# A feed-forward layer folded into the last attention unit, a reordered first unit, and finer waits in layer 0

### What does this kernel compute?

```python
def layer0(x):                                   # x: [8, 128, 512]
    y = einsum('bsi,boi->bso', x, weight[adapter_ids])            # one 512x512 weight per batch
    logits = y @ gate_w.T                                         # 8 experts, top 2, softmax
    low = einsum('bsd,erd->ebsr', y, lora_A)                      # rank 16
    return x + y @ base_w.T + base_b + 2.0 * lora(low, lora_B, gate)

def layer1_attention(x1):                        # 32 query heads, 8 key/value heads of 128
    q, k, v = x1 @ Wq.T, x1 @ Wk.T, x1 @ Wv.T
    q, k = rope(rmsnorm(q), pos), rope(rmsnorm(k), pos)
    scores = q . concat(k_cache[pages], k) / sqrt(128)            # 512 cached + 128 own keys
    return softmax(masked scores) . concat(v_cache[pages], v) @ Wo.T

def layer1_ffn(y):
    q = y @ Wq_w.T; scores = q @ keys.T                           # 64 experts, top 16, softmax
    z = (y @ A_w.T).reshape(64, 8) * gate                         # rank 8 each
    return 2.0 * z @ B_w.T

x1 = x + layer0(x);  out = x1 + layer1_ffn(layer1_attention(x1))
```

### What was edited?

Layer 0: the constant and the base loads get semaphores of their own. VectorE no longer waits for all constants ahead of its first batch, but for the expert numbers at the first gate and for the other four in `masks`. The base weights are split in two halves, and TensorE's first base product waits for the high parts first and for the low parts ahead of its second pass; the LoRA low part is waited for only in step 1. SyncE asks for the weights of batch 3 (`next_w(3)`) ahead of the page table.

Unit 0: TensorE does the last low-rank product after the projection of k and v, the last x1 turn after the first turns of P, and waits for the last low part of x1T before the first PV product. VectorE does the last low part before the first maximum, the last x1 after the last bias, and the x1T low part after the second low part of P. ScalarE stores x1 after the four exponentials and x1T after the second high part of P, and waits for that store at the end of the unit.

Feed-forward: it becomes part of the attention block and uses tiles and PSUM banks of attention. The turns and inside products of batches 0 and 1 and the gate of batch 0 are put between the operations of the last unit; the rest follows, written out instead of looped. GpSimd's copies fall away. The load of x1 is issued before the last unit's transfers. Not shown below: the helper functions `result`, `turn_z`, `turn_q`, `key_scores`, the ScalarE helpers and `gated`, whose operations are those of before; only their tiles have other places (for the scores and the gate, parts of a weight buffer and of the bank of the inside product).

```diff
@@ -239,9 +241,9 @@
         sp.dma_start(ident[:, :], t["ident"]).then_inc(s_ident, 16)
         sp.dma_start(lg_raw, t["lgT"].rearrange("(k p) n -> p k n", p=128)).then_inc(s_low_w, 16)
         load_w(1)
-        sp.dma_start(iota8[:, :], rows(t["expert"], E0)).then_inc(s_const, 16)
+        sp.dma_start(iota8[:, :], rows(t["expert"], E0)).then_inc(s_iota, 16)
         sp.dma_start(base_raw[:, :, :], t["baseT"].rearrange("(k p) n -> p k n", p=128)).then_inc(s_base, 16)
-        sp.dma_start(lb_raw, t["loraBT"]).then_inc(s_base, 16)
+        sp.dma_start(lb_raw, t["loraBT"]).then_inc(s_lb, 16)
         sp.dma_start(bias, rows(t["base_b"], D)).then_inc(s_bias, 16)
         load_x(0, 0)
         sp.dma_start(keyno, t["keyno"].rearrange("(o n) -> o n", o=1).to_broadcast([B, L])).then_inc(s_const, 16)
@@ -265,11 +267,11 @@
             wait_alone(sp, s_tick_sp, (s_ws, b - 1))
             load_wg(b, slot)
+        next_w(3)
         sp.dma_start(keep["pages"][:, :], t["pages"].rearrange("(o b) p -> o (b p)", o=1)).then_inc(s_ids, 16)
         for j in range(NPP):
             sp.dma_start(pages[PR * j:PR * j + PR, :], t["pages_by_row"][j:j + 1, :].to_broadcast([PR, B])).then_inc(s_pages, 16)
         sp.dma_start(row_in[:, :], t["row_in"]).then_inc(s_pages, 16)
-        next_w(3)
         for n in range(2, B - 2):
             next_w(n + 2)
             next_x(n, n % 2)
@@ -354,6 +356,7 @@
             V.tensor_scalar(red[1], red[1], PI_SAFE, -PI_SAFE, ALU.min, ALU.max).then_inc(s_red, 1)
         def masks():
+            dve.wait_ge(s_const, 4 * 16)
             link(V.tensor_copy(seq_c[:, :], seq_ci[:, :]))
             dve.wait_ge(s_trig, 2)
             V.tensor_scalar(mask[:, 0:L], keyno, seq_c[:, 0:1], NEG, ALU.is_ge, ALU.mult).then_inc(s_mask, 1)
@@ -384,6 +387,8 @@
             dve.wait_ge(s_exp, n + 1)
             V.tensor_scalar(den[:, :], ex[:, :], 1.0, 0.5, ALU.add, ALU.mult).then_inc(s_gate, 1)
             dve.wait_ge(s_gate, 8 * n + 4)
+            if n == 0:
+                dve.wait_ge(s_iota, 16)
             V.tensor_scalar(wb, iota8[:, :], i8f[:, 1:2], ex[:, 0:1], ALU.is_equal, ALU.mult).then_inc(s_gate, 1)
             dve.wait_ge(s_gate, 8 * n + 5)
             V.reciprocal(pr[:, :], den[:, :]).then_inc(s_gate, 1)
@@ -422,9 +427,11 @@
             y_parts(n)
             if n == 0:
-                dve.wait_ge(s_whi, 2)
-                V.tensor_tensor(base_lo, base_raw[:, :, :], base_hi.bitcast(F32), ALU.subtract).then_inc(s_wlo, 1)
-                dve.wait_ge(s_whi, 3)
+                for half in range(2):
+                    part = slice(HK2 * half, HK2 * (half + 1))
+                    dve.wait_ge(s_whi, 2 + half)
+                    V.tensor_tensor(base_lo[:, part], base_raw[:, part], base_hi[:, part].bitcast(F32), ALU.subtract).then_inc(s_wlo, 1)
+                dve.wait_ge(s_whi, 4)
                 V.tensor_tensor(lb_lo, lb_raw, lb_hi.bitcast(F32), ALU.subtract).then_inc(s_wlo, 1)
             if n > 0:
                 low_parts(n - 1)
@@ -443,7 +450,6 @@
         dve.wait_ge(s_whi, 1)
         V.tensor_tensor(lg_lo, lg_raw, lg_hi.bitcast(F32), ALU.subtract).then_inc(s_wlo, 1)
         quarter_on()
-        dve.wait_ge(s_const, 5 * 16)
         schedule(step)
         rotate_k()
         finish_k()
@@ -492,8 +498,10 @@
                 x1T_hi(n - 2)
             y_hi(n)
             if n == 0:
-                act.wait_ge(s_base, 32)
-                A.activation(base_hi, base_raw[:, :, :], ACT.Copy).then_inc(s_whi, 1)
+                act.wait_ge(s_base, 16)
+                A.activation(base_hi[:, 0:HK2], base_raw[:, 0:HK2], ACT.Copy).then_inc(s_whi, 1)
+                A.activation(base_hi[:, HK2:KT], base_raw[:, HK2:KT], ACT.Copy).then_inc(s_whi, 1)
+                act.wait_ge(s_lb, 16)
                 A.activation(lb_hi, lb_raw, ACT.Copy).then_inc(s_whi, 1)
                 act.wait_ge(s_red, 2)
                 A.activation(trig[1], red[1], ACT.Sin).then_inc(s_trig, 1)
@@ -521,23 +529,21 @@
         schedule(step)
         x1T_hi(B - 2)
-        def last_x1():
-            store_x1(B - 1)
+        def last_x1T():
             x1T_hi(B - 1)
-        def last_store():
             store_x1T(B - 1)
-            act.wait_ge(s_stT, 16 * B)
-        return (lambda: store_x1T(B - 2)), (lambda: low_parts(B - 1)), last_x1, last_store
+        return (lambda: store_x1T(B - 2)), (lambda: low_parts(B - 1)), (lambda: store_x1(B - 1)), last_x1T
     def tensor(pe, project_kv, project_q):
         PE = nc.tensor
-        def product(out, pairs, start=True, stop=True):
+        def product(out, pairs, start=True, stop=True, second=None):
             terms = [(a[i], w[j]) for i, j in ((0, 0), (0, 1), (1, 0)) for a, w in pairs]
             for m, (a, w) in enumerate(terms):
+                if second is not None and m == len(pairs):
+                    pe.wait_ge(*second)
                 mm = PE.matmul(out, a, w, start=start and m == 0, stop=stop and m == len(terms) - 1)
             return mm
@@ -584,11 +590,13 @@
             product(p_lg[:, 0:NLG], [((yT_hi[:, k, :], yT_lo[:, k, :]), (lg_hi[:, k, :], lg_lo[:, k, :]))
                                      for k in range(KT)]).then_inc(s_lg, 1)
             if n == 0:
-                pe.wait_ge(s_wlo, 3)
+                pe.wait_ge(s_whi, 3)
             else:
+                if n == 1:
+                    pe.wait_ge(s_wlo, 4)
                 low_out(n - 1, 1 - slot)
             product(p_r[slot][:, :], [((yT_hi[:, k, :], yT_lo[:, k, :]), (base_hi[:, k, :], base_lo[:, k, :]))
-                                      for k in range(KT)], stop=False).then_inc(s_base_mm, 1)
+                                      for k in range(KT)], stop=False, second=(s_wlo, 3) if n == 0 else None).then_inc(s_base_mm, 1)
             if n > 0:
                 x1_turn(n - 1)
             if n == B - 2:
@@ -600,7 +608,7 @@
         adapter(0)
         pe.wait_ge(s_ident, 16)
         schedule(step)
-        return (lambda: low_turn(B - 1)), (lambda: low_out(B - 1, 1)), (lambda: x1_turn(B - 1))
+        return (lambda: low_turn(B - 1)), (lambda: low_out(B - 1, 1)), (lambda: x1_turn(B - 1)), (lambda: pe.wait_ge(s_xtlo, B))
     def base_read(pool):
...
+def layer1_ffn(nc, ctx, t, dram, keep, out, junk, bank, b_kv, b_q, b_y, b_o, s_ya, s_klo, s_vs):
...
+    a_w, b_w = parts(0, NZ + RD), parts(KT * (NZ + RD), D)
+    keysT = sb("keysT", [RD, NE])
+    xT = keep["xT"]
...
+    assert (B - 1) * CH + KT * 128 <= WCOLS
+    x1 = keep["rope"][:, :, :, :, :].rearrange("p b a c d -> p b (a c d)")
+    res = [(keep["base_raw"] if b < KT else keep["raw"])[:, b % KT] for b in range(B)]
+    def turned(a):
+        return a.rearrange("p (k n) -> p k n", k=KT)
+    p_y = [turned(b_y[:, :])] + [turned(bank[1][:, 0:512])] * (B - 1)
+    p_z = [[b_kv[:, :], b_q[:, :]], [bank[0][:, 0:512], bank[0][:, 512:1024]]]
+    p_qT = [p_z[slot][0][0:RD, 256:384] for slot in range(2)]
+    p_s = [p_z[slot][0][:, 384:384 + NE] for slot in range(2)]
+    p_zT = turned(bank[1][:, 512:1024])
+    p_o = b_o[:, :]
+    s_tick_sp, s_tick_dve, s_tick_pool = sem("f_tick_sp"), sem("f_tick_dve"), sem("f_tick_pool")
+    s_in = sem("f_in")
+    s_x1 = sem("f_x1")
+    s_yT = sem("f_yT")
+    s_yhi, s_ylo = sem("f_yhi"), sem("f_ylo")
+    s_z = sem("f_z")
...
+    def sync(sp):
+        def loads():
+            sp.dma_start(keysT[:, :], t["keysT"]).then_inc(s_in, 16)
+            sp.wait_ge(keep["s_st"], 16 * B)
+            sp.dma_start(x1, dram["x1"].rearrange("b p n -> p b n")).then_inc(s_x1, 16)
+        def stores():
+            for n in range(B):
+                sp.wait_ge(s_res, n + 1)
+                sp.dma_start(out[n:n + 1].rearrange("o p n -> (o p) n"), res[n]).then_inc(s_out, 16)
+            sp.wait_ge(s_out, 16 * B)
+        return loads, stores
+    def tensor(pe):
+        PE = nc.tensor
+        def turn_y(n):
+            pe.wait_ge(s_ya, (HK - 1) * B + n + 2)
+            for k in range(KT):
+                mm = PE.transpose(p_y[n][:, k], yacc[:, n, 128 * k:128 * k + 128], ident[:, :])
+            mm.then_inc(s_yT, 1)
+        def inside(n):
+            slot = n % 2
+            if n == 0:
+                pe.wait_ge(keep["s_ws"], UNITS + B - 1)
+            pe.wait_ge(s_ylo, n + 1)
+            terms = [(i, j, k) for i, j in PASSES for k in range(KT)]
+            for m, (i, j, k) in enumerate(terms):
+                for half, width in enumerate((HZ, HZ + RD)):
+                    mm = PE.matmul(p_z[slot][half][:, 0:width], yT[i][:, slot, k], a_w[j][:, k, HZ * half:HZ * half + width],
+                                   start=(m == 0), stop=(m == len(terms) - 1))
+            mm.then_inc(s_z, 1)
...
+        def rest():
+            for n in range(1, B):
+                if n > 1:
+                    inside(n)
+                if n < B - 1:
+                    turn_y(n + 1)
+                if n > 1:
+                    result(n - 2)
+                turn_q(n)
```

(138 more changed lines are left out.)

331 lines of the change are left out of this document (114 added, 217 removed).

### Where does the old version spend its time?

How to read it: one execution, slowest core, us unless ns; L and a number is a source line. 1 busy time by engine, 2 the same in 40 slices (tenths; PEclk the granted TensorE clock), 3 DMA queues, 4 the chain that set the end, 5 groups by cost and what they waited for, 6 DMA issues and landing times. The chain is left out here.

```text
span 1272.8 us, 32555 instructions
## 1 busy us (share of the span) xinstructions
PE 1235.2 (97%) x7142; PEld 1063.6 (84%) x7142; DVE 862.1 (68%) x2201; ACT 680.6 (53%) x1888; POOL 724.7 (57%) x811
## 2 busy tenths in 40 slices
PE   6996999999999999999999999999999999999797
PEld 3775888888888888888888888888888888888586
DVE  4564766777777666777676667767776677777365
ACT  3233655555566555555666555555665555556221
POOL 2344666666666666666666666666666666666100
PEclk8997999999999999999999999999999999999899
DMA  8953344333344443343433433333334433432111
GB/s 270 310 188 118 102 113 109 91 108 104 111 112 107 110 113 100 95 111 104 112 111 105 113 105 93 110 104 111 112 107 110 113 98 97 109 106 69 61 40 42
DMA packets 216634, 143.30 MB, mean 113 GB/s; under 512 B 163859, under 2 KB 177052, under 8 KB 216612
## 3 DMA queue, kind: packets, MB, share of 16 engines
q1 hardware_dynamic: 191332, 77.31, 24.4%
q10 hardware_dynamic: 20160, 48.96, 10.9%
q0 software_dynamic: 5120, 16.78, 4.7%
HBM read 134.43 MB, written 8.53 MB: 112 GB/s over the span
## 5 line engine op out<-in xcount | busy, mean ns | idle before, releaser
L930 ACT ACTIVATE P<-P,nb,rstd 128x640 f32<-128x640 f32 x256 | 235.3, 920 | 331.0 <-DVE nb L1026 324.7
L1020 DVE CUSTOM_DVE_ANT_0 P<-bank,mask 128x640 f32<-128x640 f32 x256 | 211.2, 825 | 124.4 <-PE bank L815 117.1
L910 ACT ACTIVATE pT_hi<-bank 128x512 fp32r<-128x512 f32 x320 | 179.6, 613 | 104.0 <-PE bank L834 103.9
L1002 DVE TENSOR_TENSOR pT_lo<-bank,pT_hi 128x512 fp32r<-128x512 f32 x320 | 201.8, 677 | 1.6 <-ACT pT_hi L910 1.6
L834 PEld LDWEIGHTS bank<-ident,P 128*128 128x128 f32 x1280 | 147.1, 141 | 38.8 <-ACT P L930 21.5
L834 PE MATMUL bank<-ident,P 128*128 128x128 f32 x1280 | 175.0, 276 | 3.3 <-ACT P L930 3.3
L1121 POOL TENSOR_TENSOR oT_lo<-oT,oT_hi 128x512 fp32r<-128x512 f32 x64 | 82.4, 1288 | 137.6 <-ACT oT_hi L914 137.6
L841 PE MATMUL b_o<-pT_hi,v_hi 128*128 128x512 f32 x320 | 138.8, 434 | 4.5 <-DVE pT_lo L1002 4.5
L793 PE MATMUL b_q<-wg_hi,xT 128*128 (+1 forms) x512 | 138.3, 392 | 0.0
L841 PE MATMUL b_o<-pT_lo,v_hi 128*128 128x512 f32 x320 | 126.7, 396 | 0.0
L841 PE MATMUL b_o<-pT_hi,v_lo 128*128 128x512 f32 x320 | 126.2, 394 | 0.0
(11 more groups left out here) (202 smaller groups left out, 2655.2 us busy)
## 6 DMA issues: line engine op xcount, KB each, us to landing
xT<-x1T_dram ACTq DMA_DIRECT2D x62, 512.0 KB, 4.3
wg_raw<-in_wg SPq DMA_DIRECT2D x71, 320.0 KB, 4.3
raw<-in_kT SPq DMA_DIRECT2D x1024, 16.0 KB
bc<-rden_dram SPq DMA_DIRECT2D x64, 256.0 KB, 3.1
mask<-mask_dram ACTq DMA_DIRECT2D x62, 160.0 KB, 4.4
adapter<-in_loraT SPq DMA_DIRECT2D x5, 1024.0 KB, 6.5
x1T_dram<-base_raw ACTq DMA_DIRECT2D x8, 512.0 KB, 3.1
adapter<-in_xT SPq DMA_DIRECT2D x8, 256.0 KB, 7.3
```

The costliest lines, as they stand in the source:

```text
L910: A.activation(pT_hi[:, k % NPT], bank[(k % 4) // 2][:, 512 * (k % 2):512 * (k % 2) + 512], ACT.Copy).then_inc(s_pth, 1)
L930: A.activation(P[:, h], P[:, h], ACT.Exp, bias=nb[:, h:h + 1], scale=rstd[:, par, h:h + 1], accum_out=den[:, h:h + 1]).then_inc(s_ex, 1)
L1002: V.tensor_tensor(pT_lo[:, k % NPT], bank[(k % 4) // 2][:, 512 * (k % 2):512 * (k % 2) + 512], pT_hi[:, k % NPT].bitcast(F32), ALU.subtrac ...
L1020: V.tensor_tensor_reduce(out=halves(P[:, h]), in0=bank[h % 2][:, :].rearrange("p (t n) -> p t n", t=2)[:, :, 0:NKEY // 2], in1=halves(mask ...
```

### How fast was the old version?

| what | value |
|---|---|
| median of 3 runs | 1274.66 us |
| the profiled execution | 1274.62 us, span 1272.8 us |
| TensorE matmul busy (PE) | 1235.2 us, 97% |
| VectorE busy (DVE) | 862.1 us, 68% |
| ScalarE busy (ACT) | 680.6 us, 53% |
| GpSimd busy (POOL) | 724.7 us, 57% |
| mean granted TensorE clock | 0.988 of full speed |
| 0 to 24 us | PE busy 15.00 us, DMA engines 0.83 busy, 277 GB/s |
| 100 to 120 us (unit 0) | PE busy 12.68 us, granted clock 0.84 |
| 120 to 300 us | PE busy 179.59 of 180 us |
| 1180 to 1200 us (last unit) | PE busy 13.78 us, granted clock 0.85 |
| 1240 us to the end | PE busy 26.34 us, granted clock 0.99 |

### What did the forecast say?

TensorE was taken to set the time where the change acts, except at three seams where it waits. Gains of 3.5 + 4 + 9.5 = 17 us from 1274.66 gave 1257.5 us, range 1252 to 1264.

### What happened to the run time?

Faster: a run takes 1.2% less time than it did.

The changed kernel took 1260.91 us, the median of 4 runs (1259.44 to 1261.62), against 1274.88 us before, the median of 4 runs (1273.7 to 1278.83): a ratio of 0.9884 with a 95% interval of 0.986 to 0.9907. The profiled execution took 1261.59 us, its span is 1259.5 us (1272.8 before).
The traces can be laid side by side at four points: the first score product of unit 0, that of unit 1, that of the last unit, and the end of the span. The columns are differences of such starts in microseconds.

A forecast was written before the change was run, and what follows sets the result against it.

The forecast's parts named there:

- three seams: Start, unit 0 and end: the places where TensorE waits; elsewhere where the change acts, TensorE sets the time.
- the sum of 17 us: Whole kernel: 3.5 us at the start, 4 in unit 0 and 9.5 at the end, off 1274.66 us.
- Layer 0, predicted 3.5 us: Start: VectorE goes on, base product runs from near 20 to 24, next adapter product waits for weights until about 27.
- the earlier request for batch 3's weights: Start: requesting these weights earlier keeps later steps fed; no size of its own given.
- Unit 0, predicted 4 us: Unit 0: store's wait moves to the unit's end, the low part behind a projection; 4 us won after some comes back.
- the amount that was to come back: Unit 0: some of the gain is lost because two 0.6 us operations move between others; no separate total given.
- The end, predicted 9.5 us: Last unit and feed-forward: inside products of batches 0 and 1 issued earlier; third starts near 1206, 9.5 us earlier.
- the 3 to 5 that were allowed for: End: time in us allowed for the last output product, starting near 1200 instead of 1196.5.
- What is won at a seam stays won: Body of the attention units: TensorE is almost always busy there, so seam gains should last; no size given.

### Why was the prediction right in sign and place, and 3 us too high in its sum?

The main cause of the 13.3 us in the span (1272.8 to 1259.5) is at the end, where 7.33 us were won: 3.24 us from folding the feed-forward into the attention block and 4.09 us from putting its first steps between the operations of the last unit. In a kernel with the block folded in but these steps left behind the last output product, the stretch from the last unit's first score to the end was 93.94 us, against 97.18 before and 89.85 with the whole change; it took 1266.43 us, against 1260.91 us for the whole change and 1274.88 us before. Layer 0 won 3.13 us and unit 0 another 2.32 us. The prediction was 1257.5 us with a range of 1252 to 1264, so it was right that the kernel gets faster, and by its three seams (layer 0, unit 0 and the end); the sum of 17 us was 3 us too high, by too large a term for unit 0 and too large a term for the end.

- **Layer 0, predicted 3.5 us, measured 3.1: right in size.** (Four traces with the whole change in layer 0 lie 2.3 to 4.9 us ahead of the trace before, so the closeness of 3.1 to 3.5 is in part luck.) That VectorE is released, that the base product follows near 20 and ends near 24, and that the batch 2 load then sets the pace at about 27 was all said; measured were 20.60, 23.6 and 25.98. The base product also ran at a granted clock of 1.00 and took 2.8 us, where it had taken 4.9 us, for the most part at 0.50. What the prediction left out is the clock behind it: TensorE waited 1.96 us for the load, the granted clock was 0.67 from 26.0 to 31.2, and the adapter product took 5.40 us instead of 3.60. In another kernel with the same start it stayed at 3.70 us after nearly the same wait (1.84 us), and unit 0's first score came 1.73 us earlier. Two edits of layer 0, the split waits for the constants and the base weights in two halves, are needed together: with only the constants' waits split the kernel took 1273.25 us (10 runs), TensorE standing 4.02 us at the LoRA low part; with only the base weights' halves 1273.88 us, TensorE standing 3.35 us because of the constants. Against the kernel before, measured beside them at 1274.75 and 1275.3 us, neither can be told from nothing. The third edit, the earlier request for batch 3's weights, was to keep later steps fed; TensorE stands at no load behind batch 2, before or after, so it won nothing that shows, and it was not run alone.
- **Unit 0, predicted 4 us, measured 2.3: the term was too large.** That ScalarE's wait for the store is the loss was right: with that wait moved alone the kernel took 1271.26 us against 1274.75, and unit 0 fell from 25.68 to 22.59 us, more than the 2.32 us of the full reorder. (Three traces with the old order gave 25.58 to 27.03 us for unit 0, three with the new one 23.17 to 24.96 us.) The failed step is the amount that was to come back. The prediction counted two operations of 0.6 us moved between others; in fact one of them, the x1T low part, stands behind the rotation of k and a low part of P on VectorE, and TensorE's first PV product waits for it until 115.75, although its own input was there at 113.2. With it moved ahead of the rotation the wait fell from 4.68 to 2.80 us and unit 0 from 23.36 to 20.17 us, half of that behind the wait, where the granted clock was 1.00 instead of 0.72.
- **The end, predicted 9.5 us, measured 7.3: the mechanism was right, two costs were too small and one gain was not counted.** The forecast was that the last output product starts 3.5 us later than before and the third inside product 9.5 us earlier; counted from the last unit's first score they were 5.2 us later and 6.7 us earlier. First, the low part of batch 0's result waits 1.44 us for ScalarE and takes 0.69 us on VectorE, ahead of a normalisation and the last two maxima; the turns of P begin 9.66 us after the last unit's first score instead of 7.42. The prediction's sum has no delay there. With the low part behind the normalisation it was 8.68 us, and the stretch to the end 0.76 us shorter; the rest of the 2.2 us stays open. Second, the low part of batch 1 and the gate ahead of the last normalisation were priced at 4.1 us and were near that (0.69 and 3.63 us, up to 1192.61), but they leave TensorE idle for 3.45 us, and the granted clock is then 0.50 from 1195.8 to 1201: the output product took 5.5 us, above the 3 to 5 that were allowed for (4.6 us before, after 3.19 us of idling). With the gate behind the normalisation, and its exponential behind the last high part on ScalarE, the idle time vanished, the product took 3.0 us at a clock of 1.00, and the kernel 1255.59 us. Third, in the other direction, folding alone won 3.24 us where the idle time at the seam was 1.06: another 1.5 us is the clock (an inside product of 4.5 us became 3.0), and 0.7 us lies in later steps and stays open.
- **What is won at a seam stays won: right.** The 62 units between took 1048.25 us before and 1047.73 after, with TensorE busy throughout.
- The Trainium skill, "TensorE: Matmul & The Clock Gate", Part 1, describes the slow state as the default, which activity releases, with 1.2 and 2.4 GHz as its two levels. The traces agree in that the same output product took 5.5 us after 3.45 us of idling and 3.0 us without. Idling did not always bring the lower level: the adapter product took 5.40 us after waits of 1.96 and 2.64 us, and 3.70 us after 1.84 and 1.93 us.
- The Trainium skill, "PSUM — Partial Sum Buffer", section "Engine vs sequencer instructions", calls the queues of ScalarE, VectorE and GpSimd strictly first in, first out. The trace agrees: the normalisation of unit 62 and the last two maxima of the last unit stood behind one low part that waited 1.44 us.

### What carries over to other kernels?

When work of a later stage is put between operations of a critical unit, its price can lie less in its busy time on the engine with the gap than in its place in the queues of the others, as here, where a gate on VectorE ahead of the last normalisation cost 5 to 6 us: the small operation that feeds it must stand behind whatever the critical chain needs next, or its wait becomes the chain's. Price an idle gap on TensorE as the gap plus the clock it may cost afterwards; here a gap of 3.45 us cost another 2.4 us (5.5 instead of 3.0 us for the product behind it). Where two waits hide one behind the other, removing one alone can win nothing, so a null result of one edit does not say what the pair is worth: here each alone brought unit 0 forward by 0.6 to 0.7 us, about as much as a second trace of the unchanged start differed from the first (0.6 us), and both together by 2.3 to 4.9 us.

### What did the runs show of the hardware?

- After idle times of 1.8 to 2.6 us TensorE's granted clock sometimes fell to its lower level and sometimes did not. In four kernels whose instructions are the same up to there, the batch 2 adapter product waited 1.96 and 2.64 us and took 5.40 us in two, and waited 1.84 and 1.93 us and took 3.70 us in the other two. Those 1.7 us go from one profiled execution to another without any edit behind them: unit 0's first score came at 98.56 and 99.42 in the first two and at 96.83 and 97.45 in the other two, differences as large as some of the effects looked for.
- The same output product (12 matmuls of 128x512) took 3.0 us without idling ahead of it, 4.6 us after 3.19 us of idling in all five kernels that have this gap, and 5.5 us after 3.45 and 3.46 us in two others. The last result product took 3.0 us in one kernel and 4.6 us in another, after the same waits of 0.60 and 1.41 us.
- In the stretch from 1190 to 1200 us the granted clock was 0.73 with 6.55 us of TensorE busy, and 1.00 in the kernel with the gate moved, with 9.47 us busy.
- The LoRA low part on VectorE, 128x512, took 1.75 us in the kernel before and with the constants alone, and 0.68 us in the changed kernel. GpSimd's 128x512 addition ran beside it in all three (3.34, 2.08 and 1.84 us); in the first two it had begun 2.1 and 0.9 us before the low part, in the changed kernel at the same moment. Whether this order is what lengthens the low part was not tested; the low part is a piece of the 4.02 us that TensorE waited with the constants alone.
